# A graph kernel on one core: VectorE's order ahead of the first pair, and two more warming matmuls

## The diff under test

VectorE's instructions ahead of and within the first pair stand in another order. The low parts of the first form (`form_lo(L)`) and the shift of the normalisation come ahead of the low parts of the second weight's chunks 2 and 3. The four rests of turned h (`twice_rest`) follow one another, where two of them stood between splits of y. The low parts of W_V's chunks 2 and 3 and of W_O are spread over other places between splits of y. TensorE's warming matmuls are seven in place of five.

```diff
--- before.py
+++ after.py
@@ -170,7 +170,7 @@
             return low_banks[kind][1][:, (j - 1) * P:(2 * j - 1) * P]
 
 
-        WARM = 5
+        WARM = 7
         LAST = PAIRS - 1
         LAST_BANKS = {
             ("x1_ready", 0): (flat(gram[0][1]), ("y_lin", GP, LAST, 1)),
@@ -883,26 +883,31 @@
             turned_weights_lo(G, (0, 1))
             load_statistics(0, 0, range(C))
             mean_variance(0, st0, mv0, "stat0", "var0")
+            form_lo(L, range(DC))
+            shift(0, mv0, rs0, nm0, "rstd0", "norm0")
             turned_weights_lo(G, (2, 3))
-            shift(0, mv0, rs0, nm0, "rstd0", "norm0")
-            form_lo(L, range(DC))
             form_twice(L)
             square_adj()
-            raw_lo(wv_s, raw_v, "c_wv_hi", "c_wv_lo")
+            raw_lo(wv_s, raw_v, "c_wv_hi", "c_wv_lo", (0, 1))
             form_lo(G, range(DC))
-            twice_rest(0, lambda j: GRAMS[j], (0, 1))
+            twice_rest(0, lambda j: GRAMS[j])
+            raw_lo(wv_s, raw_v, "c_wv_hi", "c_wv_lo", (2,))
 
             def first_pair():
+                w_o_lo = lambda j: raw_lo(wo_s, raw_o, "c_wo_hi", "c_wo_lo", (j,))
                 split_y(0, L, (0,))
-                twice_rest(0, lambda j: GRAMS[j], (2,))
+                raw_lo(wv_s, raw_v, "c_wv_hi", "c_wv_lo", (3,))
                 split_y(0, L, (1,))
-                twice_rest(0, lambda j: GRAMS[j], (3,))
+                w_o_lo(0)
                 split_y(0, L, (2,))
                 form_twice(G)
                 split_y(0, L, (3,))
-                for j in range(DC):
-                    raw_lo(wo_s, raw_o, "c_wo_hi", "c_wo_lo", (j,))
-                    split_y(0, G, (j,))
+                w_o_lo(1)
+                split_y(0, G, (0,))
+                w_o_lo(2)
+                split_y(0, G, (1,))
+                w_o_lo(3)
+                split_y(0, G, (2, 3))
                 scalars()
                 dve.wait_ge(S["mm_inexact"], 1)
                 dve.tensor_reduce(most_inexact[:], rows[0:1].rearrange("p a n -> p (a n)"), mybir.AxisListType.X,
```

## What the kernel has to compute

```python
h = jnp.maximum(_layernorm(x, axis=-1), 0.0)           # x: (32, 256, 512), adj: (256, 256)
# first layer, for each of the 32 batch entries
z_l, z_g, v = h @ W_lang.T, h @ W_grav.T, h @ W_V.T    # weights 512 x 512
zn  = z_l / jnp.maximum(norm(z_l), EPS)
A_l = jnp.maximum(zn @ zn.T, 0.0) * not_eye
d2  = jnp.maximum(sq + sq.T - 2.0 * z_g @ z_g.T, 0.0)  # sq: row sums of z_g * z_g
A_g = jnp.exp(-d2 / (2.0 * sigma * sigma)) * not_eye
K   = w_l * rows_to_one(A_l * adj) + (1.0 - w_l) * rows_to_one(A_g * adj)
x   = x + (K @ v) @ W_O.T
# second layer
h = jnp.maximum(_layernorm(x, axis=-1), 0.0)
x = x + einsum('bnf,nm->bmf', h, adj * adj) + bias
```

## Where the time went without the edit

| what | before |
|---|---|
| median of 3 runs | 842.01 us (840.85 to 842.07) |
| the profiled execution's own time, and its span | 842.85 us, 840.9 us |
| busy: TensorE, VectorE, ScalarE, GpSimd | 817.9, 614.6, 391.5, 252.3 us |
| TensorE busy from 21.20 to 29.70 us | 8.50 us |
| TensorE busy from 45.70 to 75.00 us, and from 75 to 800 us | 29.30 us, 725.00 us |
| TensorE busy from 800 to 841 us, granted clock there | 24.16 us, 0.77 |
| ScalarE's four high parts of the first form | 1.47 us from 17.64 us on |

### Profiler output for the unedited kernel

The page is one execution under the profiler, slowest core; times in us unless marked ns, Lnnn a source line. Parts: engine busy times, 40 slices in busy tenths (PEclk is TensorE's granted clock), DMA queues, the critical chain, the costliest instruction groups (busy, mean ns, idle before and its releaser), DMA issues.

```text
span 840.9 us, 12613 instructions
## 1 busy us (share of the span) xinstructions
PE 817.9 (97%) x3970; PEld 675.7 (80%) x3970; DVE 614.6 (73%) x1684; ACT 391.5 (47%) x699; POOL 252.3 (30%) x290
## 2 busy tenths in 40 slices
PE   7999999999999999999999999999999999999974
PEld 6888888888888888888888888888888888888852
DVE  4755868677786868778786867778687777958467
ACT  3735354453536445344535544453644535364242
POOL 1001051333315142341415234231613433151124
PEclk9999999999999999999999999999999999999987
DMA  7101002020110202010030302002020301101002
GB/s 274 51 1 51 1 1 100 1 101 0 51 48 0 100 0 100 0 72 28 0 100 0 100 0 99 0 15 85 0 100 0 100 0 40 60 0 50 2 0 101
DMA packets 22323, 38.53 MB, mean 46 GB/s; under 512 B 2464, under 2 KB 4768, under 8 KB 22304
## 3 DMA queue, kind: packets, MB, share of 16 engines
q1 hardware_dynamic: 22304, 38.28, 13.3%
HBM read 21.50 MB, written 16.78 MB: 46 GB/s over the span
## 4 chain that ended last, share of the span: by engine, by line
PE 94%; DVE 3%; ACT 1%; issue 1%; DMA 1%; POOL 0%; DVEq 0%; POOLq 0%
PE ring L253 38%; PE gram L253 21%; PE ring L329 9%; PE gram L329 5%; PE gram L331 4%; PE ring L331 4%; PE gram L357 3%; PE gram L309 2%; PE gram L386 2%; PE rows L364 2%; PE gram L285 1%; PE ring L309 1%; DVE st L711 1%; DMA kernels<-in_w_lang_t 1%; PE ring L274 0%
## 5 line engine op out<-in xcount | busy, mean ns | idle before, releaser
L562 ACT ACTIVATE q_sb<-gram 128x512 f32<-128x512 f32 x64 | 38.0, 593 | 161.2 <-PE gram L253 161.2
L253 PE MATMUL ring<-w_vo_hi,hT_hi 128*128 128x512 f32 x256 | 105.2, 411 | 0.0
L253 PE MATMUL ring<-w_vo_half,hT_lo 128*128 128x512 f32 x256 | 100.6, 393 | 0.0
L689 DVE TENSOR_TENSOR v_lo<-ring,v_hi 128x512 fp32r<-128x512 f32 x64 | 44.1, 690 | 77.2 <-ACT v_hi L523 77.2
L253 PE MATMUL ring<-w_vo_lo,hT_hi 128*128 128x512 f32 x256 | 100.5, 393 | 0.0
L253 PE MATMUL gram<-y_hi,hT_hi 128*128 128x512 f32 x256 | 99.7, 389 | 0.0
L253 PE MATMUL gram<-y_hi,hT_lo 128*128 128x512 f32 x256 | 99.7, 389 | 0.0
L253 PE MATMUL gram<-y_lo,hT_hi 128*128 128x512 f32 x256 | 99.6, 389 | 0.0
L523 ACT ACTIVATE y_hi<-ring 128x512 fp32r<-128x512 f32 x86 | 50.9, 593 | 73.4 <-PE ring L331 62.7
L815 DVE SCALAR_TENSOR_TENSOR h1s_lo<-h,h1s_hi 128x512 fp32r<-128x512 f32 x64 | 45.3, 712 | 49.1 <-POOL h L199 48.7
L1019 POOL TENSOR_SCALAR c_ve<-mv 128x4 f32<-128x4 f32 (+1 forms) x17 | 4.5, 265 | 251.6 <-DVE mv L722 251.6
(11 more groups left out here) (177 smaller groups left out, 1935.0 us busy)
## 6 DMA issues: line engine op xcount, KB each, us to landing
x_in<-in_x SPq DMA_DIRECT2D x64, 256.0 KB, 2.9
out<-x SPq DMA_DIRECT2D x60, 256.0 KB, 2.0
kernels<-in_w_lang_t SPq DMA_DIRECT2D x2, 512.0 KB, 5.0
x<-in_w_grav_t SPq DMA_DIRECT2D x2, 512.0 KB, 6.9
x_in<-in_w_v SPq DMA_DIRECT2D x1, 1024.0 KB, 9.6
q_sb<-in_w_o_t SPq DMA_DIRECT2D x1, 1024.0 KB, 11.6
out<-x_in SPq DMA_DIRECT2D x4, 256.0 KB, 2.7
adj_raw<-in_adj SPq DMA_DIRECT2D x1, 256.0 KB, 7.4
```

The lines of the kernel that those rows point to most:

```text
L253: mm = pe.matmul(dst, lhs(a, t), rhs(b, t), start=(t == 0 and (a, b) == passes[0]), stop=(t == terms - 1 and (a, b) == passes[-1]))
L562: act.activation(q_sb[:, c, :], GRAMS[c], ACT.Copy).then_inc(S["q_copied"], 1)
L689: dve.tensor_tensor(dst, src, f(hi), ALU.subtract).then_inc(S[done], 1)
```

## A guess before measuring

TensorE, almost without a pause behind 45.65 us, was taken to set the end, so only its opening pauses and slow work could yield gain. 842.0 - 2.57 - 1.4 gave 838.0 us, range 836.4 to 840.2.

## On the chip

The edit hardly moved the run time (-0.48%).

The changed kernel takes 837.61 us (median of 6 runs, 835.87 to 838.5) against 842.04 us before (6 runs). The ratio is 0.9952, 95% interval 0.994 to 0.9963: faster by 0.48%, about 4 us (3.1 to 5.1); the medians themselves lie 4.4 us apart. The profiled execution took 838.5 us with a span of 836.4 us, 4.5 us shorter than that of before.

The account below looks back on a forecast made before the run.

Parts of the forecast that it names:

- 1.90 us: Ahead of the second form: its low-part order lets VectorE finish the first form's low parts, and TensorE restart, 1.90 us sooner.
- 1.4 us for the two more warming matmuls: Ahead of the first weight turn: filling the 0.93 us pause raises the clock sooner; an estimated 1.4 us reaches the end.
- 0.42 + 0.25 us for the rests in a row and for the sooner weight splits: Waits ahead of y's fourth chunk (0.42 us) and the weight product (0.25 us) were to go.
- 2.57 us: Opening: sum of the sooner second form and the two removed waits, without the warming's gain.
- the opening's gain reaches the end: Whole kernel: behind 45.65 us TensorE hardly pauses and sets the end, so time removed from the opening shortens the kernel.
- no new wait: Opening: moved weight parts, 1.34 us of work, would still be ready before TensorE wants them two form rows later.

## Looking back

### Why the time came out as predicted, and where the reasons did not hold

**The main cause.** VectorE makes the first form's low parts ahead of two low parts of the second weight, so TensorE's wait ahead of the second form falls from 2.42 to 0.49 us. With this move alone the kernel took 839.19 us against 842.46, 3.2 us less (2.1 to 4.3), of the 4 us (3.1 to 5.1) that the whole change brings.

**The prediction took 1.90 us for it, the length by which the wait gets shorter. This term was too small.** The wait did get shorter by 1.93 us. But with the old order TensorE, after that wait of 2.4 us, went on at its lower level in two of three profiles: a granted clock of 0.51 (about 1.2 of 2.4 GHz), passes of 0.63 us in place of 0.40, and 3.49 us in place of 1.94 for the first twelve matmuls, 1.55 us lost. In the third, the profile of before, it did not. So that profile did not show this price. With ten idle matmuls in the wait of the old order, and the second form released as late as with the wait empty (in each case 8.12 to 8.13 us after the turn of the second weight began), the kernel took 840.91 us against 842.31, 1.6 us less (0.6 to 2.6): this is the price of letting TensorE stand idle there, on average over the executions and apart from the wait's own length. With the wait filled the second form ran at the upper level in both profiles, with a granted clock of 1.00. 1.93 + 1.6 is 3.5 us, within the interval of the 3.2 us measured for the move. In the three profiles of the new order the wait is about 0.5 us, and the level never fell behind it. The Trainium skill, "TensorE: Matmul & The Clock Gate", section "HAM oscillation — how this bites in real kernels", describes bursts of matmuls that each begin at the lower level because the engine had waited in between; the passes of 0.63 us behind the wait agree. The Trainium skill's example there has longer waits; here 2.4 us was enough, in two profiles of three.

**The prediction took 1.4 us for the two more warming matmuls, which were to fill the pause ahead of the first weight turn and let the clock rise sooner. This step failed.** With seven in place of five as the only edit the kernel took 842.69 us against 842.46, ratio 1.0004 (0.9995 to 1.0013), and with the new order and only five it took 838.08 us, ratio 0.9947 (0.9934 to 0.996), the whole gain. The step read two things out of one profile that belong to that execution. The first is the pause of 0.93 us ahead of the first weight turn: with five warming matmuls four other profiles had none, 0.15, 0.39 and none, as the weights landed sooner (4.0 to 4.4 us after their issue, median of the two loads, against 5.0). The second is the lower level in the first form, where the first matmul took 0.78 us: in those four profiles it took 0.48 to 0.50 us with five as well. (The 0.47 us that the prediction set against it is the second form's first matmul, of the same shape.) Nor did seven bring the work behind them forward: the second weight's turn began at 10.97 to 11.57 us in those four profiles, and at 10.92, 11.30 and 12.03 us in the three with seven. The same page of the Trainium skill, section "Part 1: The HAM clock gate (the "warmup" mystery)", says that the point of the rise moves from run to run, and the traces agree: the first twelve turns took 2.15 to 2.82 us with five warming matmuls, and 2.77 and 1.93 us in the two profiles with seven in which they ran in one piece. And the turns that the step wanted at half their time took 2.77 us in the changed kernel. What such an execution gains ahead of the long wait it mostly lost behind it in the old order: in the profile with seven alone, 1.55 of 1.76 us.

**The prediction took 0.42 + 0.25 us for the rests in a row and for the sooner weight splits. The mechanism held.** Both waits are gone in the profile after. The stretch from the turn of h to the first gram product is 0.98 us shorter (26.64 against 25.66 us), 0.67 of it the two waits as the profile lists them. Each of the two cost 0.16 us more than it is listed with: from the matmuls ahead of the wait to the one behind it, start to start, it took 1.26 and 1.31 us before, and 0.68 and 0.90 us after, 0.58 and 0.41 us less. Successive passes start 0.23 us apart but are listed with 0.39 us each, so the idle time is counted only from a later end. With these parts alone the kernel took 841.42 us against 842.46, 1.2 us less (0.3 to 2.2).

**The sum.** 2.57 us (1.90 + 0.42 + 0.25) and 1.4 us together came close to the measured 4.4 us between the medians by luck, because the errors were about as large as each other: 1.4 us too much for the warming, some 1.3 us too little for the move (3.2 against 1.90), and 0.3 us by the profiles, 0.5 by the runs, too little for the two small waits. That the opening's gain reaches the end held: it is 3.93 us at the first gram product and 4.5 us at the end of the span. The prediction counted with no new wait, and only a small one came. Behind the move TensorE waits 0.3 us for the second form's first low part, as it did before. Where y begins with the second form, after the fourth chunk, its first pass starts 0.40 us after the matmul ahead of it (35.46 to 35.86 us) where before it was 0.23 (39.11 to 39.34): 0.17 us, too short to be listed as idle.

**Open.** What decides whether an execution of the old order falls to the lower level at the long wait is not shown; the one profile in which it did not fall is also the one in which the level had risen last (first form's first matmul at 0.78 us). Nor need the fall stand right behind the wait: near the end of the kernel, behind a wait of 2.79 us, the first passes still took 0.39 to 0.47 us, and those from 829.01 us on (before) and from 823.79 us on (after) 0.58 to 0.63. That seven warming matmuls bring something in the new order is not shown either.

### What to carry to other kernels

A wait of TensorE can cost more than its length, because the work behind it may run at half the clock (here a granted clock of 0.51 behind 2.4 us): compare the first passes behind the wait with the same passes later, and in more than one execution. Filling the wait with idle matmuls shows this part by itself; taking the wait away brings both. The opening of one profile (when weights land, when the clock rises) is one draw: before pricing a change by it, look whether other executions have it.

### What was not expected of the hardware

Behind a wait of 2.4 us TensorE ran at its lower level in two of three profiled executions, twelve matmuls of the second form each time; no fall followed the waits of about 0.5 us in the three profiles of the new order. Sooner work ahead of such a wait bought nothing: starts of the second weight's turn at 11.30 and 13.06 us, 1.76 us apart, led to turns of h at 29.82 and 30.02 us. The granted clock of the profile shows the fall behind the long wait (0.51), but not the rise at the start: it reads 1.00 from 8.6 to 9.6 us in the profile of before, while the first form's first matmul took 0.78 us there against 0.47 later. In this opening the level is read from the matmuls' own times.
